# Blocks stored as long rows, two of them loaded in mid-pass, a fourth pair buffer and constants issued first

**Profile.** How to read it: one execution, slowest core, us unless ns; L and a number is a source line. 1 busy time by engine, 2 the same in 40 slices (tenths; PEclk the granted TensorE clock), 3 DMA queues, 4 the chain that set the end, 5 groups by cost and what they waited for, 6 DMA issues and landing times.

```text
span 5175.7 us, 55473 instructions; the slowest of 8 cores (5141.6 to 5175.7 us)
## 1 busy us (share of the span) xinstructions
PE 4432.7 (86%) x20756; PEld 2033.3 (39%) x20756; DVE 2352.8 (45%) x3268; ACT 524.4 (10%) x692; POOL 205.0 (4%) x387
## 2 busy tenths in 40 slices
PE   4969999999999999979969979699899731999950
PEld 2424444444444444434434434344344321344420
DVE  4555445445445545534435545366464344122222
ACT  4320000000000000000000000000000133000011
POOL 0000000000000000000000000000000000000000
PEclk9989999999999999989989989899999865999985
DMA  5876655656556556576688878889887787244448
GB/s 164 173 160 120 109 103 109 107 103 110 105 103 112 103 104 113 102 189 142 140 219 195 204 204 196 224 194 200 221 202 201 196 242 241 49 98 87 97 125 309
DMA packets 323077, 798.85 MB, mean 154 GB/s; under 512 B 20728, under 2 KB 182912, under 8 KB 289408
## 3 DMA queue, kind: packets, MB, share of 16 engines
q0 software_dynamic: 63088, 356.61, 42.1%
q1 hardware_dynamic: 203808, 382.49, 22.1%
q10 hardware_dynamic: 55920, 56.19, 3.6%
HBM read 940.93 MB, written 210.89 MB: 223 GB/s over the span
## 4 chain that ended last, share of the span: by engine, by line
PE 79%; DMA 6%; ACTq 5%; DVE 5%; issue 2%; ACT 2%; SPq 1%; DVEq 0%
PE P L453 64%; PE P L345 13%; ACTq L1128 5%; DMA ft<-sc_f 2%; DMA lx<-t_sb 2%; DMA xm<-x_in 1%; SPq L1225 1%; DVE CB L661 1%; DMA sc_x<-xm 1%; PE P L597 1%; DMA esel_sb<-esel_c 1%; DVE xm L873 1%; DVE bns L876 1%; DVE f_ring L952 0%; DVE bns L631 0%
## 5 line engine op out<-in xcount | busy, mean ns | idle before, releaser
L453 PE MATMUL P<-slot,ws 128*128 128x512 bf16 x5040 | 1117.0, 383 | 182.7 <-ACT c_sb L1077 157.5
L731 DVE TENSOR_TENSOR ws<-raw,raw 128x2048 bf16<-128x2048 bf16 (+2 forms) x628 | 696.7, 1109 | 766.1 <-PE P L453 766.1
L453 PE MATMUL P<-XS,ws 128*128 128x512 bf16 x3744 | 836.1, 380 | 39.5 <-DVE ws L731 39.5
L453 PEld LDWEIGHTS P<-slot,ws 128*128 128x128 bf16 x5040 | 495.9, 99 | 791.5 <-issue 207.8
L453 PEld LDWEIGHTS P<-XS,ws 128*128 128x128 bf16 x3744 | 366.9, 98 | 483.4 <-issue 43.5
L453 PE MATMUL P<-XQ,ws 128*128 128x512 bf16 x2496 | 553.1, 380 | 2.3 <-DVE ws L731 2.3
L453 PE MATMUL P<-XS,raw 128*128 128x512 bf16 x2464 | 544.4, 379 | 0.0
L345 PE MATMUL P<-XQ,wb 128*128 128x512 bf16 x2048 | 455.0, 380 | 1.1 <-DVE hw_sb L940 1.1
L453 PE MATMUL P<-slot,raw 128*128 128x512 bf16 x2016 | 448.2, 379 | 0.0
L752 DVE TENSOR_TENSOR u_sb<-c_sb,P 128x512 f32<-128x512 f32 x158 | 108.6, 687 | 617.3 <-PE P L453 404.7
L453 PEld LDWEIGHTS P<-XQ,ws 128*128 128x128 bf16 x2496 | 244.6, 98 | 298.3 <-issue 5.0
(11 more groups left out here) (160 smaller groups left out, 2376.4 us busy)
## 6 DMA issues: line engine op xcount, KB each, us to landing
raw<-w_ff_p POOLq DMA_DIRECT2D x155, 1024.0 KB, 14.6
sc_p<-acc SPq DMA_DIRECT2D x80, 1024.0 KB, 5.0
acc<-sc_p SPq DMA_DIRECT2D x80, 1024.0 KB, 13.4
raw<-w_dn_p POOLq DMA_DIRECT2D x96, 832.0 KB, 12.1
raw<-w_dn_p POOLq DMA_DIRECT2D x64, 768.0 KB, 12.4
hx<-HB SPq DMA_DIRECT2D x39, 896.0 KB, 4.9
slot<-hx ACTq DMA_DIRECT2D x20, 1664.0 KB, 25.9
wb<-w_b_p POOLq DMA_DIRECT2D x32, 1024.0 KB, 8.7
```

The lines of the kernel that those rows point to most:

```text
L453: inst = pe.matmul(bank[BANK_OF[i]][:, :], wt[:, o + k * 128:o + (k + 1) * 128], x[:, k * NT:(k + 1) * NT], start=(k == 0 and not ADDS[i]) ...
L731: v.tensor_tensor(ws[j][:, 0:n], x, y, op).then_inc(vw, 1)
```

**Old kernel.**

| quantity | value |
|---|---|
| time, median of 3 runs | 5183.59 us (5176.43 to 5730.07) |
| time of the profiled execution | 5177.28 us |
| its span, slowest core | 5175.7 us |
| TensorE (PE) busy | 4432.7 us, 86% |
| VectorE (DVE) busy | 2352.8 us, 45% |
| ACT busy | 524.4 us, 10% |
| 2310 to 2580 us (inside pass 1): PE busy, granted clock, DMA share | 270.00 us, 1.00, 0.66 |
| 2580 to 2650 us (end of pass 1): PE busy, granted clock, DMA share | 30.98 us, 0.72, 0.96 |
| DMA queue of ACT | 55920 packets, 56.19 MB, 3.6% of 16 engines' span |

**Computes.**

```python
def _L0_attn_ref(hidden_states, ...):              # H=4096, S=1024, F=9984, G=6
    approx_up = hidden_states @ up_w.T
    gate_pre = hidden_states @ gate_w.T
    delta = gate_pre - local_point
    ...
    approx_out = approx_up @ local_approx_output.T
    for idx in range(G):
        ...
        approx_out = approx_out + tmp @ fuse_weight[:, :, idx].T
    ffn_out = silu(hidden_states @ ffn_gate_w.T) * (hidden_states @ ffn_up_w.T) @ ffn_down_w.T
    return approx_out + ffn_out
...
x = x + _layernorm(_L0_attn_ref(_layernorm(x), ...))
x = x + _layernorm(_L0_ffn_ref(_layernorm(x), ...))   # x @ W_base.T + top-2 of 8 LoRA experts
```

**Patch.** The scratch tensors hx, lx and sc_p get the partition as an outer dimension, so that a partition's part of a load is one row: 13 KB for a block of 13 pairs, where it was 13 rows of 1 KB. The stores of pairs still write rows of 1 KB. Blocks 0 and 1 of the next pass are issued in group 4 of the pass before, not at the end of the pass before that one. CB has four buffers in place of three; the block sums are taken in another order, so that B01 and B10 are overwritten by S3 and S4. The weight sum T1 of group 0 gets a buffer of its own and moves into the last step of stage one, with the last of the x sums. The five constants are issued by SyncE (SP) ahead of x, no longer by ACT.

```diff
-    hx = scratch("hx", [7, N_PAIR, 128, NT], BF16)
-    lx = scratch("lx", [SC, 128, T_CORE], BF16)
-    sc_p = scratch("sc_p", [HP, 4, 128, NT])
+    hx = scratch("hx", [7, 128, N_PAIR * NT], BF16)
+    lx = scratch("lx", [128, SC * T_CORE], BF16)
+    sc_p = scratch("sc_p", [HP, 128, 4 * NT])
...
+    CAT_BUF = [i % 4 for i in range(20)] + [1, 0, 2, 1]
...
     def dve_up_gate(v):
         for s in range(SC):
-            if 2 <= s < 7:
-                if s == 2:
-                    v.wait_ge(p1, 32)
-                x_sums(v, s - 2)
+            if 3 <= s < 7:
+                x_sums(v, s - 3)
             for op, n in V_OPS:
+                if s == SC - 1 and op == "dk" and n == 1:
+                    weight_sum(v, 0, T1)
+                    v.wait_ge(cat_out[3], cat_all(3))
+                    x_sums(v, 4)
...
     def dve_groups(v):
         v.wait_ge(p0s, 4 * SC)
         v.wait_ge(v0s, v_len * SC)
-        weight_sum(v, 0, T1)
-        v.wait_ge(cat_out[0], 16 * SC)
-        v.wait_ge(cat_out[1], 16 * SC)
+        v.wait_ge(cat_out[0], cat_all(0))
...
     def act_groups(s_):
-        s_.wait_ge(v0s, v0n(SC - 1, "c2", 1))
+        s_.wait_ge(v0s, v0n(SC - 1, "t6", 1))
...
-                if q + 1 <= N_PASS:
-                    s_.wait_ge(pm, pmn(g, M7))
-                    if q + 1 < N_PASS:
-                        load_block(s_, q + 1, 0)
-                        load_block(s_, q + 1, 1)
+            if g >= G_D and hp == 4 and p + 1 < N_PASS:
+                load_block(s_, p + 1, 0)
+                load_block(s_, p + 1, 1)
 
     def load_block(e, q, i):
...
-        e.dma_start(slots[seq % 9][:, 0:m * NT].rearrange("p (k t) -> p k t", k=m),
-                    hx[BLOCK_OF[i], q0:q0 + m].rearrange("k p t -> p k t")).then_inc(
-                        slot_in[seq % 9], 16)
+        e.dma_start(slots[seq % 9][:, 0:m * NT],
+                    hx[BLOCK_OF[i]][:, q0 * NT:(q0 + m) * NT]).then_inc(slot_in[seq % 9], 16)
...
     def scalar_program(s_):
-        s_.dma_start(ident[:, :], ident_d).then_inc(const_in, 16)
...
-        s_.dma_start(esel_sb[:, :], esel_d).then_inc(const_in, 16)
...
     def sync_program(sp):
+        sp.dma_start(ident[:, :], ident_d).then_inc(const_in, 16)
...
+        sp.dma_start(esel_sb[:, :], esel_d).then_inc(const_in, 16)
...
-                sp.dma_start(hx[:, 3 * s + j].rearrange("i p t -> p i t"),
-                             CB[j][:, 0:7 * NT].rearrange("p (i t) -> p i t", i=7)).then_inc(
-                                 cat_out[j], 16)
-            sp.dma_start(lx[s], t6_sb[:, :]).then_inc(t6_out, 16)
+                k = (3 * s + j) * NT
+                sp.dma_start(hx[:, :, k:k + NT].rearrange("i p t -> p i t"),
+                             CB[CAT_BUF[3 * s + j]][:, :].rearrange("p (i t) -> p i t", i=7)).then_inc(
+                                 cat_out[CAT_BUF[3 * s + j]], 16)
+            sp.dma_start(lx[:, s * T_CORE:(s + 1) * T_CORE], t6_sb[:, :]).then_inc(t6_out, 16)
```

More of the change, by code:

```diff
@@ L34 @@
 SUM_OF = {M1: T1, M5: T5, M2: T2, M6: T6, M7: T7}
-S3, S4, S1, S6, S7, B11, B00, B01, B10 = range(9)
+S3, S4, S1, S6, S7, B11, B00 = range(7)
+B01, B10 = S3, S4
 BLOCK_OF = (S3, S4, S1, B11, B00, S6, S7)
@@ L117, in build_core_program @@
     s_sb = at("s_sb", W0 + 34 * KB, [128, NT])
-    HB = at("HB", W0 + 36 * KB, [128, 9 * NT], BF16)
+    HB = at("HB", W0 + 36 * KB, [128, 7 * NT], BF16)
     slot_at = (W0 + 45 * KB, R0, R0 + 13 * KB, R0 + 26 * KB, X0 + 16 * KB, X0, R0 + 39 * KB,
@@ L129, in build_core_program @@
     tb_sb = at("tb_sb", W0 + 30 * KB, [128, NT])
-    CB = [at("CB%d" % j, W0 + (32 + 9 * j) * KB, [128, 9 * NT], BF16) for j in range(3)]
-    t6_sb = at("t6_sb", W0 + 59 * KB, [128, 2 * NT], BF16)
+    CB = [at("CB%d" % i, o, [128, 7 * NT], BF16)
+          for i, o in enumerate((W0 + 32 * KB, W0 + 39 * KB, W0 + 46 * KB, R0 + 64 * KB))]
+    t6_sb = at("t6_sb", W0 + 53 * KB, [128, 2 * NT], BF16)
+    ws_first = at("ws_first", W0 + 55 * KB, [128, 2048], BF16)
     s0x = at("s0x", R0 + 72 * KB, [128, HC * 128], BF16)
@@ L200, in build_core_program @@
     rawf_in = sem("rawf_in")
-    cat_out = [sem("cat_out%d" % j) for j in range(3)]
+    cat_out = [sem("cat_out%d" % i) for i in range(4)]
     t6_out = sem("t6_out")
@@ L281, in build_core_program, with cat_uses, cat_all @@
         V_AT[op, n_] = v_len
+    CAT_BUF = [i % 4 for i in range(20)] + [1, 0, 2, 1]
+    def cat_uses(i):
+        return CAT_BUF[:i + 1].count(CAT_BUF[i])
+    def cat_all(b):
+        return 16 * CAT_BUF.count(b)
     def v0n(s, op, n):
@@ L300, in build_core_program @@
         "up": ("u", "w", "c01", "w2", "c10", "c11", "h11", "s", "c00", "h00",
-               "S3", "S4", "S1", "S6", "S7"),
+               "S6", "S7", "S1", "S3", "S4"),
         "set": ("u", "w", "w2", "c11", "s", "c00"),
@@ L403, in weights @@
         if i in SUM_OF:
-            return ws[SUM_OF[i]], 0
+            return (ws_first if g == 0 and i == M1 else ws[SUM_OF[i]]), 0
         return (raw_first if g == 0 else raw[g % 2][0]), (0 if i == M3 else m * 128)
@@ L652, in dve_norm_in, with sums @@
                     "p (c t) -> p c t", c=8)).then_inc(v1, 1)
-    def sums(v, buf, size, done):
+    def sums(v, buf, done, n0):
         def part(i):
[L657 to L661, removed]
+            return buf[:, i * NT:(i + 1) * NT]
+        v.tensor_tensor(part(S6), part(B00), part(B01), ALU.add).then_inc(done, 1)
+        v.tensor_tensor(part(S7), part(B10), part(B11), ALU.add).then_inc(done, 1)
+        v.tensor_tensor(part(S1), part(B00), part(B11), ALU.add).then_inc(done, 1)
+        v.wait_ge(done, n0 + 1)
+        v.tensor_tensor(part(S3), part(B01), part(B11), ALU.subtract).then_inc(done, 1)
+        v.wait_ge(done, n0 + 2)
+        v.tensor_tensor(part(S4), part(B10), part(B00), ALU.subtract).then_inc(done, 1)
     def x_sums(v, i):
@@ L709, in dve_up_gate @@
                     v.wait_ge(a0s, a0n(s, 1, (A_T1, A_T3, A_T5)[j]))
-                    sums(v, CB[j], NT, v0s)
+                    sums(v, CB[CAT_BUF[3 * s + j]], v0s, v0n(s, op, n) - 5)
     def weight_sum(v, g, j):
@@ L730, in weight_sum @@
             v.wait_ge(pm, pmn(g - 1, (M1, M5, M2, M6, M7)[j]))
-        v.tensor_tensor(ws[j][:, 0:n], x, y, op).then_inc(vw, 1)
+        to = ws_first if g == 0 and j == T1 else ws[j]
+        v.tensor_tensor(to[:, 0:n], x, y, op).then_inc(vw, 1)
     def dve_groups(v):
@@ L772, in dve_groups @@
                     v.wait_ge(h_out, 16 * (g // 2))
+                else:
+                    v.wait_ge(cat_out[1], cat_all(1))
                 v.tensor_tensor(HB[:, B01 * NT:(B01 + 1) * NT], gq[1], be, ALU.mult).then_inc(ve, 1)
@@ L806, in dve_groups @@
                 elif g == G_D:
-                    v.wait_ge(ve, ven(G_D - 1, "S7"))
+                    v.wait_ge(ve, ven(G_D - 1, "S4"))
                 elif k == "set":
@@ L827, in dve_groups @@
                 v.wait_ge(ve, ven(g, "h00"))
-                sums(v, HB, NT, ve)
+                sums(v, HB, ve, ven(g, "h00"))
             else:
@@ L1055, in act_up_gate @@
                     slot = (B10, B11)[n] if odd else (B00, B01)[n]
-                    if n == 0 and s > 0 and not odd:
-                        s_.wait_ge(cat_out[j], 16 * s)
+                    i = 3 * s + j
+                    if n == 0 and cat_uses(i) > 1 and not odd:
+                        s_.wait_ge(cat_out[CAT_BUF[i]], 16 * (cat_uses(i) - 1))
                     src = up
@@ L1061, in act_up_gate @@
                         src = (tb_sb, ta_sb)[m % 2][:, :]
-                    s_.activation(CB[j][:, slot * NT:(slot + 1) * NT], src,
+                    s_.activation(CB[CAT_BUF[i]][:, slot * NT:(slot + 1) * NT], src,
                                   AF.Copy).then_inc(a0s, 1)
     def act_groups(s_):
-        s_.wait_ge(v0s, v0n(SC - 1, "c2", 1))
+        s_.wait_ge(v0s, v0n(SC - 1, "t6", 1))
         s_.wait_ge(a0s, a0n(SC, 0, 0))
@@ L1199, in scalar_program @@
     def scalar_program(s_):
-        s_.dma_start(ident[:, :], ident_d).then_inc(const_in, 16)
-        s_.dma_start(lp_sb[:, :], lp_pc).then_inc(const_in, 16)
-        s_.dma_start(df_sb[:, :], df_bc).then_inc(const_in, 16)
-        s_.dma_start(bb_sb[:, :], bb_pc).then_inc(const_in, 16)
-        s_.dma_start(esel_sb[:, :], esel_d).then_inc(const_in, 16)
         act_norm_in(s_)
@@ L1216, in sync_program @@
     def sync_program(sp):
+        sp.dma_start(ident[:, :], ident_d).then_inc(const_in, 16)
+        sp.dma_start(lp_sb[:, :], lp_pc).then_inc(const_in, 16)
+        sp.dma_start(df_sb[:, :], df_bc).then_inc(const_in, 16)
+        sp.dma_start(bb_sb[:, :], bb_pc).then_inc(const_in, 16)
+        sp.dma_start(esel_sb[:, :], esel_d).then_inc(const_in, 16)
         for tt in range(8):
@@ L1224, in sync_program @@
                 sp.wait_ge(v0s, v0n(s, "c%d" % j, 1))
-                sp.dma_start(hx[:, 3 * s + j].rearrange("i p t -> p i t"),
```

(28 more changed lines are left out.)

**Outcome.** The kernel now needs 1.6% less time.

The changed kernel's undisturbed executions took 5087.26, 5103.88 and 5105.97 us, against 5176.43, 5179.47 and 5183.59 us for the kernel before in the same comparison: a ratio of 0.9844, 95% interval 0.9810 to 0.9878, so 1.6% faster. In the changed kernel's views L467 stands for the large products, L1147 for the load of a block, L1244 for the store of a CB pair and L1098 for the copy c_sb.

The account below looks back on a forecast made before the run. The prediction took TensorE to bound the kernel nearly everywhere, with gains where it stands still: 161 us at the boundaries plus 15 and 8 in stage one, 184 off 5177, giving 4993 us (4945 to 5060 in 8 of 10 cases).

Parts of the forecast that it names:

- the 184 us forecast: Whole kernel: total time saved off 5177 us, from 161 at the boundaries plus 15 and 8 in stage one.
- the wait for ACT goes: Start of the five down passes: long rows shrink load issue to almost nothing, removing TensorE's 157.5 us wait for c_sb.
- how much waiting remains for the blocks: Down-pass boundaries: 7 us of waiting remain at each, turning 181 us of waits into about 35.
- 28 us for the five that stay: At a boundary: five blocks at about 5.5 us of all DMA engines each, beside weights and partial sums.
- the clock: Behind each boundary stop: the lower clock gives back perhaps 3 us each, 15 us in all.
- 161 us were forecast: The five down-pass boundaries: sum of the time saved there by shorter waits and clock given back.
- 15 us were forecast at the start and 8 at the end: Stage one: constants ahead of x save perhaps 15 us; at its end, 8 us off the first weight sum's wait.
- The other side: Boundary stays DMA-bound at 181 us; scattered stores land some 12 us later in eight stage-one steps: 5270 us; no separate chance.

**Why the prediction was right and wrong.**

The change made the kernel 1.6% faster; 3.6% had been forecast. TensorE's wait for ACT's copy, 157.5 us, went, but its wait for blocks grew from 23.5 to 101.6 us, because five block loads per boundary share full DMA engines with weights and partial sums. The direction was right; of the 184 us forecast 90 came, and nearly all that is missing lies at the five boundaries where a down pass begins.

**Right: the wait for ACT goes.** Before, ACT's queue was held for 54.88 us at one boundary by issuing seven loads of 1,664 rows, and TensorE waited 157.5 us in all for the copy that ACT makes behind them. With 128 rows a load is issued in 0.33 us (median) and this wait is zero. With the mid-pass loads put back to the boundary and the rows left long it is zero as well, and the kernel took 5106.63 and 5108.65 us.

**Wrong, the main cause: how much waiting remains for the blocks.** The prediction let 7 us of waiting stand per boundary, 35 in all; 101.6 us were measured, 20 per boundary. It gave no working for the 7 us. It knew the DMA share of 0.96 at the boundary, took the two blocks that move into mid-pass (share 0.66) as enough relief, and counted 28 us for the five that stay, beside weights and sums that it gave no price. At the end of pass 1 the five blocks did take 25.1 us of the engines, but within the same 52 us weights took 17.4 us and partial sums 8.5, and the DMA share was 0.98. TensorE had matmuls for 29.0 of these 52 us and stood still in the rest.

The chip shows it: with the weight loads of two groups per pass left out the wait for blocks fell from 101.6 to 22.7 us and the kernel took 5000.83 and 5009.91 us; with most of the partial sums' traffic around the boundary left out too it fell to 5.4 us, and the kernel took 4972.06 to 4985.36 us, about the time that had been forecast. The cost of a block was sized well; its share of the engines was not.

The Trainium skill's page "DMA: Bandwidth & Descriptors", section "Issuing engines are not separate DMA queues", says that DMAs started by different engines run on the same 16 DMA engines and interleave. These runs agree: the wait fell from 101.6 to 22.7 us when another engine's loads were left out. Whether the engines themselves or the memory behind them is the limit was not tried.

A late issue of the loads explains little of the wait, as far as the trace shows. At the end of pass 1 ACT issued all five together at 2552.30 us, some 11 us after the first slot had come free and 5 us before the new pass's first matmul. At the end of pass 2 it issued each as its slot came free, from 2885.60 us on, 16 us before the new pass's first matmul at 2902.05. The stops for blocks were 23.3 us both times.

Before the change the same shortage looked like an issue cost. With short rows put back and the mid-pass loads kept, two loads in mid-pass held ACT for 1.28 us where the DMA share was 0.42 and for 4.17 to 4.90 where it was 0.95 to 0.99, and five at the boundary for 44.47; the first load of a batch was issued in 0.37 us either way. This fits an ACT that is held while the rows of earlier loads wait for the DMA engines; how many rows its queue can take was not tried. So the change turned about half of ACT's wait into another: 157.5 us of ACT went, 78.1 us came back as waits for blocks.

**Wrong in sign: the clock.** The prediction had shorter stops give back 15 us of lower clock. Between the fourth product of group 0, the first group behind stage one, and the last pass the waits for ACT's copy (c_sb) and for blocks fell by 79.4 us, but the time by only 63.0 us. The difference, 16.4 us, is work at the lower clock: the products that read blocks and weight sums were busy 17.9 us longer (line before and line after; busy us, mean ns, idle us before them).

```profile
L453 PE MATMUL P<-slot,ws 128*128 128x512 bf16 x5040 | 1117.0, 383 | 182.7 <-ACT c_sb L1077 157.5
L467 PE MATMUL P<-slot,ws 128*128 128x512 bf16 x5040 | 1134.9, 386 | 101.6 <-DMA slot<-hx 101.6
```

Leaving out stops under 2 us, a boundary had one or two of 19 to 43 us before, with a stretch of slow matmuls behind each; now it has two or three of 4 to 10 us, with a slow stretch behind each of them, where 12 or 13 matmuls took 4.35 to 5.62 us in place of 2.75 to 2.97. The granted clock was 0.77 and 0.80 at the ends of passes 1 and 2. The two steps together are the miss at the boundaries: 161 us were forecast and 63 measured, and of the 98 us between them 67 are waits and 31 clock.

**Nearly right: stage one.** 15 us were forecast at the start and 8 at the end. Measured were 10.4 (the first product of group 0 starts at 301.96 us, before at 312.40) and 9.0, together 19.4 us. With the constants early TensorE's first matmul came 22.7 us sooner, at 25.4 us where it was 48.1, but about half was lost again to waits for later parts of x: its first product of stage one came at 69.5 us where it was 80.8. The parts of the change in stage one were not run apart, so these shares go by their place in the trace.

**The other side did not come.** The prediction's rival had the stores of 1 KB rows, scattered at a 63 KB pitch, land 12 us later in each step of stage one, an estimate for which it named no row. Their median time from issue to landing is 15.2 us, where it was 15.3.

**What to carry to other kernels.**

Where an engine is held long by issuing a DMA, look at the DMA share of that stretch before counting the hold as removable: if the share is near 1 and the same issue is short where the engines have room (here 1.28 us for two loads at 0.42, 44.47 for five at a full share), the hold can be a backlog, and a cheaper issue then turns part of it into a wait for the data. Size what remains by all the bytes that must move in that stretch, other queues' prefetches included, and move or thin those. A wait that is cut into several stops can cost more clock than fewer, longer ones: here the waits fell by 79.4 us, but 17.9 us came back in slower matmuls.

**What the runs showed of the hardware.**

Rows of 13 KB moved hardly faster than rows of 1 KB: about 173 us of engine time for 56 MB against 186. The Trainium skill's page "DMA: Bandwidth & Descriptors", section "Specifications", gives 512 B as the smallest transfer at full rate. The small gain agrees with that.

The Trainium skill's page "DMA: Bandwidth & Descriptors", section "Issuing engines are not separate DMA queues", calls the time to start a DMA usually small relative to the DMA itself. Here seven starts took 54.88 us while the DMA engines were at 0.96, where the median load landed some 25 us after its issue, so the measurement decides.

The hold is not ACT's alone. At the end of stage one SyncE needed 17.51 us to issue three stores while three weight loads were in flight and the DMA engines were full, and 5.98 us for three just before, at a DMA share of 0.76.
